# Weight maxima spread by a transposition in place of a product, and two variance products made one of two columns

### What is the reference?

```python
# attention
t_x = jnp.einsum('bts,bsl->blt', p, g_x)
mu = jnp.mean(t_x, axis=(1, 2), keepdims=True)
var = jnp.var(t_x, axis=(1, 2), keepdims=True)
h = (t_x - mu) * jax.lax.rsqrt(var + LN_EPS) * ln_gamma + ln_beta
...
# experts
gate = jnp.einsum('btd,edf->betf', x, Wg)
up = jnp.einsum('btd,edf->betf', x, Wu)
h = jax.nn.silu(gate) * up
e_out = jnp.einsum('betf,efd->betd', h, Wd)
out = jnp.einsum('bte,betd->btd', weights, e_out)
```

### Which lines change?

The 24 spreads of weight maxima, and the one of the router's maximum, become TensorE transpositions of the same broadcast column against the same identity. The squared distance `dh2` becomes the third column of the tile that holds the mean and variance; one product with the averaging matrix reads columns 1 and 2 and writes two PSUM columns, and VectorE adds these two and the epsilon in the instruction that added the epsilon before.

```diff
-        mvh = sb("mvh", [P, 2])
+        mvh = sb("mvh", [P, 3])
+        dh2 = mvh[:, 2:3]
...
-        ps_var = bank[7][:, 1:2]
+        ps_var = bank[7][:, 1:3]
...
-                nc.scalar.activation(dh2[:], ps_mu, ACT.Square, bias=mvh[:, 0:1], scale=-1.0)
+                nc.scalar.activation(dh2, ps_mu, ACT.Square, bias=mvh[:, 0:1], scale=-1.0)
...
-                nc.vector.tensor_scalar(veh[:], ps_var, LN_EPS, None, ALU.add).then_inc(veh_ready, 1)
+                nc.vector.tensor_scalar(veh[:], ps_var[:, 0:1], ps_var[:, 1:2], LN_EPS, ALU.add, ALU.add).then_inc(veh_ready, 1)
...
-                nc.vector.bn_aggr(mvh[:], sth[:]).then_inc(mvh_ready, 1)
+                nc.vector.bn_aggr(mvh[:, 0:2], sth[:]).then_inc(mvh_ready, 1)
...
-                nc.tensor.matmul(ps_var, mean_w[:], mvh[:, 1:2], start=True, stop=False)
-                nc.tensor.matmul(ps_var, mean_w[:], dh2[:], start=False, stop=True).then_inc(var_mm, 1)
+                nc.tensor.matmul(ps_var, mean_w[:], mvh[:, 1:3], start=True, stop=True).then_inc(var_mm, 1)
...
-                nc.tensor.matmul(ps_max(n), am[:, n:n + 1].broadcast_to([P, P]), ident[:], start=True, stop=True) \
-                    .then_inc(am_spread, 1)
+                nc.tensor.transpose(ps_max(n), am[:, n:n + 1].broadcast_to([P, P]), ident[:]).then_inc(am_spread, 1)
...
-                nc.tensor.matmul(ps_max_router, am[:, NW:NW + 1].broadcast_to([P, P]), ident[:], start=True, stop=True) \
-                    .then_inc(wr_spread, 1)
+                nc.tensor.transpose(ps_max_router, am[:, NW:NW + 1].broadcast_to([P, P]), ident[:]).then_inc(wr_spread, 1)
```

More of the change, by code:

```diff
@@ L177, in build @@
         sth = sb("sth", [P, 6])
-        mvh = sb("mvh", [P, 2])
+        mvh = sb("mvh", [P, 3])
+        dh2 = mvh[:, 2:3]
         muh = sb("muh", [P, 1])
-        dh2 = sb("dh2", [P, 1])
         veh = sb("veh", [P, 1])
```

### Where does the old version spend its time?

One profiled execution on the slowest core, in us unless ns is written; L12 is line 12 of the kernel. 1 busy time (PEld: TensorE's weight loads), 2 busy tenths in 40 slices (PEclk: granted clock), 3 DMA queues, 4 the chain that ended last, 5 costly groups with the idle time before them and its releaser, 6 DMA issues.

```text
span 1103.3 us, 13661 instructions
## 1 busy us (share of the span) xinstructions
PE 1069.6 (97%) x5046; PEld 510.6 (46%) x5046; DVE 645.6 (59%) x1109; ACT 428.1 (39%) x636; POOL 493.1 (45%) x460
## 2 busy tenths in 40 slices
PE   5999888999999999999999999999999999999999
PEld 3555554444444444444444444444444444444444
DVE  3788768687745554556455545555555555554444
ACT  3587764444324432443234322343134314432221
POOL 3279893656315531455135531663166316531111
PEclk9999999999999999999999999999999999999999
DMA  5112010111101010011101110111011101100112
GB/s 178 71 53 101 20 39 1 40 39 38 40 1 34 23 51 10 1 39 39 39 1 39 39 39 1 39 39 39 1 39 39 39 1 39 39 1 1 39 39 77
DMA packets 22209, 39.68 MB, mean 36 GB/s; under 512 B 2688, under 2 KB 3584, under 8 KB 22144
## 3 DMA queue, kind: packets, MB, share of 16 engines
q1 hardware_dynamic: 21008, 38.29, 10.0%
q10 hardware_dynamic: 1136, 0.53, 0.2%
HBM read 34.62 MB, written 4.19 MB: 35 GB/s over the span
## 4 chain that ended last, share of the span: by engine, by line
PE 84%; DVE 7%; POOL 3%; issue 3%; ACT 2%; DMA 1%; SPq 0%; DVEq 0%; POOLq 0%; ACTq 0%
PE bank L1370 16%; PE bank L1372 16%; PE bank L1373 16%; PE bank L1443 10%; PE bank L1441 10%; PE bank L1442 10%; PE bank L1519 1%; PE bank L1530 1%; POOL xl L461 1%; PE bank L1483 1%; PE bank L1566 1%; PE bank L1508 1%; DMA wset<-in_L_xattn_phi_w_dram 1%; PE bank L1479 1%; POOL wset L500 1%
## 5 line engine op out<-in xcount | busy, mean ns | idle before, releaser
L1370 PE MATMUL bank<-xh,wset 128*128 128x512 f16 x896 | 340.7, 380 | 6.0 <-DVE tiles L999 1.9
L1372 PE MATMUL bank<-xl,wset 128*128 128x512 f16 x896 | 340.4, 380 | 0.0
L1373 PE MATMUL bank<-xh,wset 128*128 128x512 f16 x896 | 340.3, 380 | 0.0
L517 POOL TENSOR_TENSOR slot_l<-tiles,slot_h 128x512 f16<-128x512 f32 x128 | 148.1, 1157 | 420.7 <-ACT slot_h L679 420.5
L679 ACT CAST slot_h<-tiles 128x512 f16<-128x512 f32 x128 | 79.1, 618 | 396.0 <-PE bank L1443 164.5
L1441 PE MATMUL bank<-wset,slot_h 128*128 128x512 f16 (+1 forms) x516 | 194.7, 377 | 0.6 <-POOL slot_l L517 0.6
L1442 PE MATMUL bank<-wset,slot_h 128*128 128x512 f16 (+1 forms) x516 | 194.7, 377 | 0.0
L1443 PE MATMUL bank<-wset,slot_l 128*128 128x512 f16 (+1 forms) x516 | 194.7, 377 | 0.0
L1296 DVE SCALAR_TENSOR_TENSOR acc<-bank,coef,acc 128x512 f32<-128x512 f32 x127 | 94.9, 750 | 152.5 <-PE bank L1443 151.5
L999 DVE TENSOR_TENSOR tiles<-bank,tiles 128x512 f32<-128x512 f32 x160 | 110.3, 689 | 81.2 <-PE bank L1373 44.0
L1002 DVE SCALAR_TENSOR_TENSOR tiles<-bank,h_scale,tiles 128x512 f32<-128x512 f32 x160 | 119.6, 747 | 58.3 <-PE bank L1373 58.2
(11 more groups left out here) (167 smaller groups left out, 1125.4 us busy)
## 6 DMA issues: line engine op xcount, KB each, us to landing
raw<-in_L_ffn_Wg_dram SPq DMA_DIRECT2D x8, 1024.0 KB, 5.1
raw<-in_L_ffn_Wu_dram SPq DMA_DIRECT2D x8, 1024.0 KB, 5.1
raw<-in_L_ffn_Wd_dram SPq DMA_DIRECT2D x8, 1024.0 KB, 5.1
acc<-in_x_dram SPq DMA_DIRECT2D x8, 512.0 KB, 4.8
out_dram<-acc SPq DMA_DIRECT2D x15, 256.0 KB, 2.0
tiles<-in_ctx_dram SPq DMA_DIRECT2D x7, 512.0 KB, 3.6
tiles<-in_ctx_dram ACTq DMA_DIRECT2D x1, 512.0 KB, 5.2
wset<-in_L_xattn_ln_gamma_dram SPq DMA_DIRECT2D x1, 256.0 KB, 4.0
```

What stands on the lines that cost most here:

```text
L517: nc.gpsimd.tensor_tensor(slot_l[:, o], of, slot_h[:, o], ALU.subtract).then_inc(hl_ready, 1)
L1370: nc.tensor.matmul(ps[:], a, xh[:, form_x, k, tok], start=(fresh and k == 0), stop=False, skip_group_check=True)
L1372: nc.tensor.matmul(ps[:], a, xl[:, form_x, k, tok], start=False, stop=False, skip_group_check=True)
L1373: last = nc.tensor.matmul(ps[:], b, xh[:, form_x, k, tok], start=False, stop=(k == 1), skip_group_check=True)
```

### What were the times without the change?

| | |
|---|---|
| median of 3 runs | 1105.98 us (1105.19 to 1107.77) |
| profiled execution | 1105.2 us, span 1103.3 us |
| TensorE busy | 1069.6 us (97%) |
| VectorE busy | 645.6 us (59%) |
| ScalarE, GpSimd busy | 428.1 us (39%), 493.1 us (45%) |
| share of the chain that ended last | PE 84%, DVE 7%, POOL 3% |
| TensorE's longest waits | 9.2 us for the first weights (line 1357), 5.6 us for VectorE's logits (line 1498, two times), 4.4 us for a copy of ScalarE (line 1551), all in the first 200 us |

### What was predicted before the run?

TensorE was taken to bound the kernel where the change acts. Experts' spreads 2.3 us plus attention and router 0.7 us gave 3.0 us of 1106 saved: 1103.0 us, range 1101.3 to 1105.4.

### What happened to the run time?

New time over old: 0.9986, so close to no change.

The changed kernel takes 1104.48 us, the median of 20 runs (1102.93 to 1106.72), against 1106.05 us for 20 runs of the kernel before (1104.57 to 1107.77). The ratio is 0.9986, with a 95% interval of 0.9980 to 0.9993: 0.8 to 2.2 us faster.

What follows compares the result with a forecast made beforehand.

Steps and rivals of the forecast that it cites:

- A spread costs its full 0.22 us, and a transposition half of it: Experts' gapless TensorE products: each two-pass spread takes 0.22 us of the path, a one-pass transposition 0.11 us, saving 0.11 us.
- 21 spreads give 2.3 us, all on the path: Spreads among the experts' products: 21 savings of 0.11 us each shorten the kernel by 2.3 us, none lost in waits.
- The attention gives half of 1.5 us, 0.7: Attention and router: spreads and variance products save 1.5 us on TensorE, half counted as lost in waits, leaving 0.7 us.
- the spreads, counted at 0.4 us: Three spreads in the attention and the router's one: at most 4 x 0.11 = 0.4 us saved, before halving for waits.
- the variance products, counted at 1.1 us: Attention: one two-column product in place of two saves 0.14 us eight times, 1.1 us, before halving for waits.
- VectorE's added operand costs nothing: Attention's variance part: VectorE's instruction gets one more one-column operand, eight times, with no visible cost.
- The rival, a stall at the change between transposition and float16 products: Experts: unhidden weight loads make each spread 0.33 us, adding 2.3 us, kernel 1107.6 us; no separate chance given.

### Why was the prediction half right?

The forecast was 1103.0 us, 3.0 us below before. Measured were 1104.48 us, 1.57 us below: the right side and inside the range, but half the gain.

**The main cause of the missing half is TensorE's clock.** The spread of the fourth weight maximum, at 228 us, lies ahead of a wait of TensorE for VectorE that ends near 247 us. Made 0.11 us shorter, it only lengthens this wait, from 1.85 to 1.97 us. Behind the longer wait TensorE ran for 3.4 us at 1.2 GHz in place of 2.4, in all three profiles of kernels in which this spread was one transposition, and in none of five in which it took as long as the product. With the spread made twice, two transpositions in a row, the wait was 1.85 us again, the clock stayed at 2.4 GHz, and the kernel took 1103.05 us where the kernel before took 1105.90 beside it: 2.85 us gained, near the 3.0 forecast, with an interval of 1.8 to 3.9. The stage from the first down product (with the experts' weights Wd) to the last spread was 742.91 us, against 744.17 with the full change: 1.26 of the 1.43 us that are missing. With that one spread a transposition and all else as before, the stretch came and the stage from the first down product to the last spread grew by 1.35 us. The runs agree with the profiles: the mean clock was 0.998, its highest level, in 37 of 98 runs where this spread took 0.22 us, and in none of 42 where it took 0.11; and it was 0.992, the lowest, in 9 of those 42 and in none of the 98. The Trainium skill (TensorE: Matmul & The Clock Gate, Part 1) says that a hardware block sets the gate in front of the array by how busy TensorE has been recently, and gives the gate two states, 1.2 and 2.4 GHz. The traces agree: the windows inside the stretches are at 0.50 and those outside at 1.00, and 0.12 us more of idle time went with the fall here.

**"A spread costs its full 0.22 us, and a transposition half of it": right.** From the spread's start to the next product's it was 968.14 to 968.36 before, and 968.88 to 968.99 after. The Trainium skill (TensorE: Matmul & The Clock Gate, Terms) calls the transposition mode four times faster for float32. The trace differs and decides here: two passes became one, a factor of two.

**"21 spreads give 2.3 us, all on the path": this step failed.** Nineteen are on the path: with the fourth doubled, it was 2.01 us less than before from the first down product to the last spread and 0.11 us less behind it, which makes 19 x 0.11 us. The fourth is not, as TensorE waits for VectorE behind it. Neither is the fifth, as the product behind it waits for VectorE too, until 252 us. It started 0.54 us behind the spread before the change and 0.55 us behind it with the shorter spread (and the fourth doubled), and from the fifth spread to the sixth it was 29.04 and 29.05 us. Before, and with the fourth doubled:

```profile
251.36 0.44 PE L1577 MATMUL bank<-ident,am 128*128 128x128 f32 x2
251.90 0.39 PE L1370 MATMUL bank<-xh,wset 128*128 128x512 f16 x1
```

```profile
251.38 0.29 PE L1578 MATMUL bank<-ident,am 128*128 128x128 f32 x1
251.93 0.39 PE L1370 MATMUL bank<-xh,wset 128*128 128x512 f16 x1 [0.26 <-DVE tiles L999]
```

I had seen the gapless products of 966 to 971 us and put them for the whole of the experts' stage. The 1.85 us wait at 246 us is in the trace of before, as the largest of the waits between 200 and 1100 us. And the clock took back 1.26 us (744.17 against 742.91 us). The stretch itself adds 1.69 us up to the next spread, 24.66 against 22.97; by the spread after that 0.45 us of it are won back (28.60 us against 29.05), as the late TensorE no longer meets that small wait.

**"The attention gives half of 1.5 us, 0.7": right in size by luck.** Leaving out the turn whose length a low-clock stretch sets that comes and goes, the turns are 0.49 + 0.37 = 0.86 us shorter, and 0.07 us of it are lost ahead of the experts. But the spreads, counted at 0.4 us and then halved, gave 0.48 us when they alone were changed, and the variance products, counted at 1.1 us and then halved, gave 0.24 us when they alone were. A variance product was worth 0.22 us where it is on the path (0.21 in each of two turns with this part alone) and not the 0.14 forecast, as the distance to the transpositions behind it went from 0.36 to 0.14 us. And it is on the path in fewer turns than counted: from the second mean to the fifth, three turns took 58.18 us before and 58.18 after.

**"VectorE's added operand costs nothing": right, as far as the stages show.** The instruction went from 158 to 224 ns, eight times, and with the full change the three turns between the second mean and the fifth kept their length. With the variance part alone they took 0.09 us more, which is less than they differ between two kernels that are equal up to there (58.18 us before, 58.39 with the fourth spread alone shortened).

**The rival, a stall at the change between transposition and float16 products: did not occur.** The transposition's weights were loaded in 0.14 us while the product before it ran, and the next product started 0.11 us behind the transposition.

Put together from the two traces: -0.86 us in the turns, +0.07 up to the experts, -0.75 to the last spread, -0.12 behind it, -1.66 us in all. That this is near the measured -1.57 is partly luck, as three stages are left out of it. They hold no changed instruction, or vary between executions of one kernel: TensorE's first matmul came 0.70 us earlier, from there to the attention's first mean it took 30.98 us in place of 29.18, and the turn with the passing stretch took 1.18 us more. With them the sum is +0.62 us, as the spans of the two profiled executions are apart (1103.9 and 1103.3 us).

What stays open:

- What sets the 1.80 us ahead of the first mean. Four products at 15 us took 3.78 us in place of 1.98 at a shown clock of 1.00. In the profiles of the four kernels whose first spreads are transpositions the stage took 30.97 to 31.15 us, and in the other four 29.18, though the spreads come only behind it. If it were in every run of the full change and in none of the kernel before, the stages would give -1.66 + 1.80 = +0.14 us, or -0.56 with the first matmul 0.70 us earlier, where the runs show 0.8 to 2.2 us less. So it is not likely to be in every run; whether the change makes it more frequent, and takes a smaller part of the gain by it, is not shown.
- What makes runs of one kernel at equal mean clock differ by up to 3.4 us. This stage and the start of the first matmul, at 8.21 to 9.21 us in the eight profiles, would make 2.8 us together, but single runs without a profile don't show them. The 0.5 us by which the time rose with the fourth spread alone shortened, in place of 1.35, can lie within this scatter.
- What decides whether the clock falls. At two places a wait of 1.96 or 1.97 us was followed by the low clock and one of up to 1.86 us was not (near 247 us, and near 203 us, where a wait of 1.96 us was followed by it once and waits of 1.84 and 1.66 us were not). But the length of the wait is no rule by itself: behind a wait of 3.0 us near 110 us the clock stayed at full speed in four of eight profiles. The moment at which a wait begins moves together with its length here.

### What carries over to other kernels?

Before counting a saving of TensorE, find the wait that comes next behind it: a saving ahead of a wait for another engine is worth nothing beyond that wait, and it makes TensorE idle longer. Where a wait of a microsecond or two stands alone in a dense stream of products, look at the granted clock behind it in both traces, as 0.12 us more of idle time cost ten times that here; in such a place measure the kernel with the longer instruction kept, or the short one repeated. For effects of this size compare the distances between the same instructions in two traces, and the mean clock of all runs, beside the medians. Let the distances add up to the whole span, the stages without a changed instruction too, before setting their sum against the measured difference.

### What did the runs show that I had not expected?

- The clock fell behind a wait of 1.96 to 1.97 us and not behind one of 1.84 to 1.86 us at the same place, near 247 us, in every profile, and a repeated, useless transposition of 0.11 us took 1.26 us off the experts' stage.
- Ahead of every changed instruction, the same four float32 products took 3.78 us in four profiles and 1.98 us in the other four, with a granted clock of 1.00 in all.
- Behind the 3.0 us wait of TensorE at 109 to 112 us the clock fell in some executions and stayed in others of the same kernel: the turn then took 21.64 us in place of 20.46.
- The mean granted clock of a run comes in steps of 0.0015, one for each 3.4 us at half speed, so the time at half speed can be read from it without a trace (a stretch of 6.8 us counts as two steps).
- VectorE's addition on one column took 224 ns with its second operand from PSUM too, and 158 ns with a constant.
